# Group 0 of a gathered maximum: two strided reductions replaced by three elementwise maxima

### Which function is being tuned?

```python
B, N, C, S = 8, 2048, 256, 25                  # graphs, nodes, features, neighbours kept
mask = adj != 0
vals, idx = top_k(where(mask, -arange(N), -inf), S)      # the first 25 neighbours
feats = where(vals > -inf, h[idx], -inf)                 # (B, N, 25, 256)
agg = feats.max(axis=2)
agg = where(degree <= S, maximum(agg, 0), agg)
x = x + relu(concat([h, agg]) @ W0 + b0)
# layer 1: x = x + layernorm(relu(softmax(leaky_relu(weights), masked by adj) @ h1) + ...)
```

### What does the change do?

For group 0 alone, each half becomes elementwise maxima that fold the buffer: the first call folds rows 4 to 7 onto rows 0 to 3 in place, the second folds four rows to two and then two to one, into `part`. The two counts on `red_ok` stay; the second call waits for the first through `red_ok`, and its two operations are ordered by a semaphore.

```diff
@@ -582,6 +582,15 @@
                     if half == 0:
                         for s in GROUPS[g]:
                             dve.wait_ge(g_in[s], (k + 1) * 16)
+                    if g == 0:
+                        rows_of, done = gath[0], 2 * k * NR
+                        if half == 0:
+                            v.tensor_tensor(rows_of[:, 0:4, :], rows_of[:, 0:4, :], rows_of[:, 4:8, :], ALU.max).then_inc(red_ok, 1)
+                        else:
+                            dve.wait_ge(red_ok, done + 1)
+                            link(v.tensor_tensor(rows_of[:, 0:2, :], rows_of[:, 0:2, :], rows_of[:, 2:4, :], ALU.max))
+                            v.tensor_tensor(part[:, 0, :], rows_of[:, 0, :], rows_of[:, 1, :], ALU.max).then_inc(red_ok, 1)
+                        return
                     c = slice(half * P, (half + 1) * P)
                     v.tensor_reduce(part[:, g, c], gath[g][:, :, c].rearrange("p s c -> p c s"), AX_X, ALU.max)\
                      .then_inc(red_ok, 1)
```

### What did one profiled run look like?

One profiled execution on the slowest core, in us unless ns is written; L12 is line 12 of the kernel. 1 busy time (PEld: TensorE's weight loads), 2 busy tenths in 40 slices (PEclk: granted clock), 3 DMA queues, 4 the chain that ended last, 5 costly groups with the idle time before them and its releaser, 6 DMA issues. The chain is left out here.

```text
span 4781.4 us, 142829 instructions
## 1 busy us (share of the span) xinstructions
PE 3403.7 (71%) x56348; PEld 3028.8 (63%) x56348; DVE 4126.4 (86%) x9990; ACT 2944.0 (62%) x7050; POOL 3180.3 (67%) x3204
## 2 busy tenths in 40 slices
PE   0232336888687877888687777877687777788898
PEld 0121226777586766777576766777577766777798
DVE  4776769988999999989998999989998999997666
ACT  3333226666666666666676666666676666665776
POOL 2666777777677776777677776777777776775000
PEclk9655558999799988999799988999799998999899
DMA  5878777787677776787687776777678777775220
GB/s 171 218 214 222 188 194 191 212 211 207 171 202 213 197 209 185 215 210 208 170 211 207 200 203 185 214 208 203 172 210 209 203 206 185 216 200 127 63 80 29
DMA packets 427906, 901.34 MB, mean 189 GB/s; under 512 B 77401, under 2 KB 242914, under 8 KB 427234
## 3 DMA queue, kind: packets, MB, share of 16 engines
q0 software_dynamic: 153600, 419.64, 39.8%
q1 hardware_dynamic: 273634, 472.57, 30.1%
HBM read 757.15 MB, written 134.75 MB: 187 GB/s over the span
## 5 line engine op out<-in xcount | busy, mean ns | idle before, releaser
L523 POOL DMA_INDIRECT gath<-table,idx x3200 | 3180.1, 994 | 1203.4 <-issue 949.7
L1093 ACT ACTIVATE rb<-srcb,kd 128x512 bf16<-128x512 f32 x2048 | 1435.5, 717 | 962.9 <-DVE gt L707 952.9
L947 PE MATMUL acc<-val,gt 128*128 128x130 bf16 x24576 | 1726.7, 230 | 98.4 <-DVE gt L707 85.9
L586 DVE TENSOR_REDUCE part<-gath 128x128 f32<-128x1024 f32 (+1 forms) x768 | 1527.7, 1991 | 262.9 <-DMA gath<-table,idx 253.9
L947 PEld LDWEIGHTS acc<-val,gt 128*128 128x128 bf16 x24576 | 1571.7, 103 | 190.2 <-DVE gt L707 112.3
L707 DVE TENSOR_TENSOR gt<-rb,maskq 128x512 bf16<-128x512 bf16 x2048 | 838.9, 417 | 105.8 <-PE acc L947 51.1
L963 PE MATMUL macc<-val,maskq 128*128 128x65 bf16 x24576 | 858.6, 195 | 45.3 <-issue 40.3
L963 PEld LDWEIGHTS macc<-val,maskq 128*128 128x128 bf16 x24576 | 821.5, 99 | 50.3 <-issue 50.2
L881 PE MATMUL tps<-identb,mask_h 128*128 128x128 bf16 x2048 | 183.7, 241 | 462.9 <-ACT mask_h L1015 462.3
L881 PEld LDWEIGHTS tps<-identb,mask_h 128*128 128x128 bf16 x2048 | 137.0, 108 | 506.5 <-ACT mask_h L1015 492.4
L891 PE MATMUL kps<-w_sb,hT 128*128 128x256 f32 x1024 | 304.2, 449 | 1.2 <-ACT hT L1007 0.7
(11 more groups left out here) (132 smaller groups left out, 3695.2 us busy)
## 6 DMA issues: line engine op xcount, KB each, us to landing
adj_h<-adj SPq DMA_DIRECT2D x256, 512.0 KB
maskT_d<-mT SPq DMA_DIRECT2D x128, 512.0 KB
maskq<-maskT_d SPq DMA_DIRECT2D x128, 512.0 KB
gath<-table,idx POOLq DMA_INDIRECT x3200
srcb<-src_d SPq DMA_DIRECT2D x128, 256.0 KB
hp_d<-hps SPq DMA_DIRECT2D x128, 130.0 KB
hpl<-hp_d SPq DMA_DIRECT2D x128, 130.0 KB, 3.9
hq<-hp_d SPq DMA_DIRECT2D x32, 520.0 KB
```

Source lines behind the costliest of these rows:

```text
L523: pool.indirect_dma_start(out=gath[g][:, i, :], out_offset=None, in_=table[0:(b + 1) * ROWS], in_offset=bass.IndirectOffsetOnAxis(ap=idx[k ...
L586: v.tensor_reduce(part[:, g, c], gath[g][:, :, c].rearrange("p s c -> p c s"), AX_X, ALU.max)\
L947: ins = mm(o, gt[n % D][:, t * P:(t + 1) * P], val[:, jt * H + h, part, :], start=(jt == 0 and part == 0 and t % 2 == 0), stop=(jt == NT - ...
L1093: a.activation(rb[n % DR][:], srcb[h % 2][:], ACT.Relu, bias=kd[b % 2][:, jt, h:h + 1], scale=BIG).then_inc(relu_ok, 1)
```

### How long did it take before?

| | before |
|---|---|
| time, median of 3 | 4787.28 us |
| profiled execution: time, span | 4785.23 us, 4781.4 us |
| busy: VectorE (DVE), TensorE, GpSimd (POOL), ScalarE | 86%, 71%, 67%, 62% |
| POOL, line 523, gathers | x3200, mean 994 ns, median 949 ns, max 3152 ns; first at 65.6 us, last at 4383.0 us |
| POOL idle before gathers: issue; waiting for DVE line 586; for DVE line 577 | 958.3 us (x3151); 186.1 us (x75); 67.6 us (x9, longest 65.1) |
| DVE, line 586, 1024 elements (groups 0 and 1) | x512, 984.8 us, mean 1924 ns |
| DVE, line 586, 1152 elements (group 2) | x256, 542.9 us, mean 2126 ns |
| DVE idle before line 586, waiting for the gathers | 253.9 us (x72) |
| DVE, line 595, maximum of 256 f32 columns | x128, mean 425 ns |
| DVE, line 689, 520 f32 columns | x128, mean 693 ns |

### What did the forecast say?

GpSimd was taken to set the pace of ordinary steps, though VectorE is busiest. A stall of 81 us less a gain of 48 us gave +33 us, so about 4820 us, between 4750 and 4890.

### Faster or slower?

The edit hardly moved the run time (+0.16%).

The kernel with the change took 4793.54 us (median of 20 runs, 4780.08 to 4801.1) against 4785.9 us before (20 runs, 4772.17 to 4797.14): a ratio of 1.0016, 95% interval 1.0009 to 1.0023, so about 8 us slower. VectorE became less busy, and GpSimd more.

The account below looks back on a forecast made before the run.

Parts of the forecast that it names:

- a gain of 48 us: Where GpSimd waits for VectorE: shorter VectorE work saves 20 us in early steps and 28 us in steps that build values.
- a stall of 81 us: GpSimd's gathers in about 90 steps it paces: the new maxima hold them up by 0.9 us a step.
- GpSimd paces the ordinary steps: Ordinary steps of 31.89 us: 25 gathers take 31.2 us, and VectorE idles 2.48 us until the last gathers land.
- The maxima cost 1.22, 0.68 and 0.43 us: Group 0 on VectorE: maxima of 1024, 512 and 256 columns, 2.3 us in all, replace two reductions of 1.92 us.
- The saving is worth 48 us where GpSimd waits for VectorE: GpSimd's waits of 186.1 us: 14 x 1.45 = 20 us saved early, 7 x 4 = 28 us in steps building values.
- Elementwise work on two f32 operands holds gathers up: Gathers beside VectorE work on two f32 SBUF operands: one took 2.79 us instead of 0.95; reductions show no such stretch.
- Each of about 90 paced steps loses 0.9 us: Steps GpSimd paces: gathers start every 1.25 us, so long maxima nearly always meet one; 0.9 us (0.3 to 1.6) each.
- The gather of 2.79 us: A gather in the kernel before, 2.79 us instead of 0.95 while three two-operand elementwise operations ran back to back for 1.9 us.

### Why was the prediction right in its mechanism and wrong in its net?

Forecast were 4820 us, +33 us, as a gain of 48 us less a stall of 81 us; measured were 4793.54 us, and +7.6 us by the ratio of 1.0016. The main cause of the measured outcome is that two effects of nearly equal size oppose each other. The maxima lengthen GpSimd's gathers by 68.5 us in all (busy 3180.1 to 3248.6 us), and the shorter VectorE work takes 58.5 us off GpSimd's idle time (1203.4 to 1144.9 us). The last gather starts 10.0 us later. With three reductions of one operand and the same length in place of the maxima, which leave out part of the maximum, the stretch vanished (3176.7 us) and the kernel was about 43 us faster than before; with the maxima kept and VectorE's saving filled up again, the stretch stayed and it was about 68 us slower.

- *GpSimd paces the ordinary steps; VectorE's saving there only lengthens its waits.* Right: VectorE's wait ahead of its reductions for gathers rose from 253.9 to 437.7 us, while it became 187 us less busy (4126.4 to 3939.0 us) and the kernel no faster.
- *The maxima cost 1.22, 0.68 and 0.43 us.* Right: 1.228, 0.684 and 0.424 us. The Trainium skill, "VectorE: DVE Perf Modes", section on the TRN2 errata, gives for an f32 elementwise addition of N columns (N + 151) cycles at 0.96 GHz; the estimates by it are 1224, 691 and 424 ns, and this trace agrees within 1%.
- *The saving is worth 48 us where GpSimd waits for VectorE: 20 us in the early steps, 28 us in the steps that build values.* Right in kind, too small in size: the idle time fell by 58.5 us, by 19.6 us in the first 15 tiles and by 38.7 us in the 19 later ones where GpSimd had waited.
- *Elementwise work on two f32 operands holds gathers up, and reductions do not.* Right, and shown by the swap of the operations; but f32 is no condition, since gathers beside the attention's minimum of two bf16 tensors were stretched too, up to 1.24 us. The Trainium skill, "SBUF — State Buffer", section "Who interferes with whom", says that an elementwise operation with both inputs in SBUF contends with GpSimd's reads, and that a reduction never contends on trn2; the lengths beside the two kinds agree with both. The same section adds that an elementwise operation had not been seen to stall a DMA issued by GpSimd; here it does, 1.79 us for 0.95 us, and the measurement decides. That the indirect gather is held because it reads its row numbers from SBUF would fit, but no run here tried it.
- *Each of about 90 paced steps loses 0.9 us, because runs of 1.2 and 1.1 us meet a gather nearly always.* This is the step that failed, by its size: in the 94 tiles that GpSimd paces the gathers became 0.70 us longer a tile, and 68.5 us longer in all where 81 us were forecast. The runs did meet gathers: 109 of the 128 long maxima stretched one. But a hold cost what was left of one operation when a gather started, and not the length of the run. A gather that starts just ahead of the 1.23 us maximum is not stretched (0.95 us), one that starts 0.2 us into it takes 1.82 us, and one that starts 1.0 us into it takes 1.03 us. Over the 128 tiles the long maximum cost 0.37 us a tile (47.2 us) and the two short ones, 1.1 us in a row, only 0.13 us (17.3 us). With the 1024-column maximum cut into four that ran back to back, the stretch fell from 68.5 to 22.4 us, although the four took longer in all (1.43 against 1.23 us). The gather of 2.79 us, from which the forecast was read, was held through four operations in a row; why no border between those let it through, and the borders between the four pieces did, is open.

The net is a difference of two terms. An error of 12.5 us in the stall (81 against 68.5) and of 10.5 us in the gain (48 against 58.5) pointed the same way and moved +33 to +10 us. The forecast's own bounds of 0.3 to 1.6 us a step put the stall between 27 and 144 us, on either side of the gain; so the sum did not settle the sign, and that the kernel came out on the slower side, as forecast, is partly luck. The outcome lies within 0.2% of the kernel before, which had been given a chance of 0.17. The rest, +10.0 us on the profiled execution against +7.6 us by the ratio, lies within the spread of the runs.

### What carries over to other kernels?

Where GpSimd issues indirect DMAs, price a VectorE operation twice: by its own length, and by what it adds to the issues that start while it runs. A reduction with one operand added nothing here; a maximum of two f32 operands in SBUF added about what was left of it (1.82 us for 0.95 us early in it, 1.03 us at its end), and four short pieces added a third of what one long one did (14.3 against 47.2 us). The cheaper form for the busiest engine can be the dearer one for the engine that sets the pace.

### What did the runs show of the hardware that was not expected?

- A reduction of 1024 f32 elements took 1.22 us when it read neighbours and 1.92 us when it read every 256th element, as the kernel's group reductions do; from 1024 to 1152 elements the strided form grew by 202 ns, about 1.6 ns an element. The Trainium skill, "SBUF — State Buffer", section "Door 1: The DMA port swizzle", says that accesses that leave a 16-byte line each pay a penalty; the two lengths agree with it in direction. The two forms also differ in the elements to one result, 4 against 8; but a reduction of 640 neighbours, 160 to one result, took 0.82 us, so the neighbours cost about 1 ns an element at either number.
- Cutting one maximum into four back-to-back pieces, which by itself adds instructions and time on VectorE (1.43 against 1.23 us), made the whole kernel faster than before it was changed at all: 0.9952 (0.9936 to 0.9969) against 1.0016 with the single piece.
- The kernel before already lost about 148 us to stretched gathers, twice what the change added: 62 us in gathers that started beside the operations of 520 columns that build values (lines 689, 693, 696), 33 us beside the attention's minimum of two bf16 tensors (line 707). No gather that had no elementwise operation on two tensors in its first 0.35 us took over 0.97 us, in any of the five traces.
